# Two column tiles of eighty in place of one, node loads and result stores moved to ScalarE's queue, two loop bodies in a round

## What was changed

Bodies 1 to 19 now have two column tiles, in chunks 11 and 18. The columns are copied in chunks 0 to 7 and 8 to 15, 16 in a chunk in two halves of 8: the first as before, the second after `message`. SyncE loads the halves of a second tile. The node loads and result stores of the twice-in-a-body `finish` go from SyncE's queue to ScalarE's, between its row tiles, and each load is issued earlier than it was. The loops of SyncE, ScalarE, TensorE and VectorE run two bodies in a round, GpSimd's one; the tail's work in the middle comes one body later.

```diff
--- before.py
+++ after.py
@@ -35,7 +35,9 @@
     SC = SB * U
     BODIES = (STEPS - LAG) // SB
     assert LAG + SB * BODIES == STEPS and SC % RING == 0 and LAG % 2 == 1 and SB % 2 == 0
-    MIDDLE = BODIES // 2
+
+    MIDDLE = BODIES // 2 + 1
+    assert (MIDDLE - 1) % 2 == 0 and (BODIES - MIDDLE - 1) % 2 == 0
     AT_MIDDLE = FIRST + SC * MIDDLE
     PAIRS = RAW // 2
 
@@ -69,9 +71,9 @@
 
 
 
-    COL_U = (18,)
-    COL_AT = (range(2, 18),)
-    COL_AHEAD = (7,)
+    COL_U = (11, 18)
+    COL_AT = (range(0, 8), range(8, 16))
+    COL_AHEAD = (1, 8)
     COL_TILES, COL_LOAD = len(COL_U), 8
     COL_PART = P // len(COL_AT[0])
     assert all(len(at) * COL_PART == P and at[-1] < u for at, u in zip(COL_AT, COL_U))
@@ -382,19 +384,6 @@
             for n in range(RAW, FIRST):
                 load_next_edges(n, n % RING)
 
-            def load_part(f, k):
-                sp.dma_start(groups(x_part[k], FP, FS), nodes_of(x, f * FIN, FP, FS)).then_inc(part_in[k], 16)
-                sp.dma_start(groups(h_part[k], FP, FS), nodes_of(h_table, f * FIN, FP, FS)).then_inc(part_in[k], 16)
-
-            def load_next_part(f, k):
-                if not isinstance(f, int) or f > 1:
-                    sp.wait_ge(xh_made, f - 1)
-                load_part(f, k)
-
-            def store_result(f, k):
-                sp.wait_ge(res_ready, f + 1)
-                sp.dma_start(nodes_of(out, f * FIN, FP, FS), groups(res[k], FP, FS)).then_inc(stored[k], 16)
-
             def load_more():
                 sp.wait_ge(h_stored, 16 * (len(PIECES) + 1))
                 for e in range(2):
@@ -432,13 +421,6 @@
                             load_halves(i, COL_AHEAD.index(u))
                     if t == 0 and first:
                         load_more()
-                    elif t == 0:
-                        store_result(2 * i - 2, 0)
-                        load_next_part(2 * i - 1, 1)
-                    elif t == 2:
-                        if not first:
-                            store_result(2 * i - 1, 1)
-                        load_next_part(2 * i, 0)
 
             load_body(0)
             sp.wait_ge(col_off_made, 2)
@@ -446,13 +428,11 @@
             sp.wait_ge(half_table_stored, 16)
             sp.wait_ge(row_off_made, 2)
             load_body(1)
-            with sp.Fori(2, BODIES) as i:
-                load_body(i)
+            with sp.Fori(1, BODIES // 2) as i:
+                load_body(2 * i)
+                load_body(2 * i + 1)
             for u in range(ROW_U[0]):
                 rows_part(BODIES, u)
-            load_next_part(LOOP_FIN - 1, 1)
-            store_result(LOOP_FIN - 2, 0)
-            store_result(LOOP_FIN - 1, 1)
             for e in range(2):
                 sp.wait_ge(more_ready, e + 1)
                 sp.dma_start(nodes_of(out, MORE0[e], MP, MORE[e]), more_res[e][:, :, :]).then_inc(more_stored, 16)
@@ -608,6 +588,22 @@
                     offsets = load_offsets(mybir.EngineType.Activation, i, r, first, past)
                     fetch_rows(act, offsets, r, first, past, rows_by_act[r])
 
+            def load_part(f, k):
+                act.dma_start(groups(x_part[k], FP, FS), nodes_of(x, f * FIN, FP, FS)).then_inc(part_in[k], 16)
+                act.dma_start(groups(h_part[k], FP, FS), nodes_of(h_table, f * FIN, FP, FS)).then_inc(part_in[k], 16)
+
+            def load_next_part(f, k):
+                if not isinstance(f, int) or f > 1:
+                    act.wait_ge(xh_made, f - 1)
+                load_part(f, k)
+
+            def store_result(f, k):
+                act.wait_ge(res_ready, f + 1)
+                act.dma_start(nodes_of(out, f * FIN, FP, FS), groups(res[k], FP, FS)).then_inc(stored[k], 16)
+
+            act.wait_ge(h_stored, 16 * (len(PIECES) + 1))
+            load_part(0, 0)
+            load_part(1, 1)
             for d in (0, D):
                 act.activation(w_twice[d:d + D, :], w_pre[0:D, :], ACT.Copy).then_inc(w_twice_made, 1)
             for t in range(TURNS):
@@ -615,10 +611,23 @@
                 first, past = 4 * t * P, min(4 * (t + 1), PAIRS_OF_ROWS) * P
                 act.activation(node_cols[:, first:past], ps_n[:, 0:past - first], ACT.Copy).then_inc(nodes_swapped, 1)
 
-            act.wait_ge(h_stored, 16 * (len(PIECES) + 1))
-            with act.Fori(1, BODIES) as i:
-                for r in range(ROW_TILES):
-                    fetch_tile(i, r)
+            act.wait_ge(row_off_made, 2)
+            store_result(0, 0)
+
+            def fetch_body(i):
+                fetch_tile(i, 0)
+                load_next_part(2 * i, 0)
+                fetch_tile(i, 1)
+                store_result(2 * i - 1, 1)
+                load_next_part(2 * i + 1, 1)
+                fetch_tile(i, 2)
+                store_result(2 * i, 0)
+
+            fetch_body(1)
+            with act.Fori(1, BODIES // 2) as i:
+                fetch_body(2 * i)
+                fetch_body(2 * i + 1)
+            store_result(LOOP_FIN - 1, 1)
             flag = act.value_load(n_outside[0:1, 0:1], min_val=0, max_val=FLAG_MAX)
             with act.If(flag > 0):
                 with act.Fori(0, GT) as t:
@@ -764,8 +773,9 @@
 
             body(0)
             pe.wait_ge(w_twice_made, 2)
-            with pe.Fori(1, MIDDLE) as i:
-                body(i)
+            with pe.Fori(0, (MIDDLE - 1) // 2) as i:
+                body(2 * i + 1)
+                body(2 * i + 2)
             pe.wait_ge(out_cols, 1)
             pe.matmul(ps_cnt[0:1, 0:2], ones[:, 0:1], outside[:, :], start=True, stop=False)
             pe.matmul(ps_cnt[0:1, 0:2], ones[0:TAIL, 0:1], tail_out[:, :], start=False, stop=False)
@@ -781,8 +791,10 @@
             pe.matmul(ps_tail_n, ones[0:TAIL, :], tail_onehot[:, :], start=True, stop=True)
             pe.matmul(ps_tail_w, tail_msg[:, :], tail_onehot[:, :], start=True, stop=True).then_inc(tail_summed, 1)
             pe.wait_ge(tail_added, 2)
-            with pe.Fori(MIDDLE, BODIES) as i:
-                body(i)
+            body(MIDDLE)
+            with pe.Fori((MIDDLE + 1) // 2, BODIES // 2) as i:
+                body(2 * i)
+                body(2 * i + 1)
 
             pe.wait_ge(added, CHUNKS - LAST)
             pe.wait_ge(upd_made, LOOP_FIN)
@@ -1080,7 +1092,7 @@
             dve.wait_ge(acc_zero, 2 + len(ZEROINGS))
 
             def body(i):
-                with_cols = not isinstance(i, int)
+                with_cols = not (isinstance(i, int) and i == 0)
                 bases = {}
                 one_hot(SC * i + FIRST, FIRST)
                 for u in range(SC):
@@ -1110,8 +1122,9 @@
             columns_of_sources()
             body(0)
             dve.wait_ge(nodes_swapped, TURNS)
-            with dve.Fori(1, MIDDLE) as i:
-                body(i)
+            with dve.Fori(0, (MIDDLE - 1) // 2) as i:
+                body(2 * i + 1)
+                body(2 * i + 2)
 
             dve.wait_ge(tail_in, 16 * 4)
             step(dve.tensor_copy(tail_dst_f[:, :], tail_dst[:, :]))
@@ -1147,8 +1160,10 @@
             dve.tensor_tensor(z, z, ps_tail_w, ALU.add).then_inc(tail_added, 1)
             dve.tensor_tensor(deg, deg, ps_tail_n, ALU.add).then_inc(tail_added, 1)
             dve.wait_ge(tail_added, 2)
-            with dve.Fori(MIDDLE, BODIES) as i:
-                body(i)
+            body(MIDDLE)
+            with dve.Fori((MIDDLE + 1) // 2, BODIES // 2) as i:
+                body(2 * i)
+                body(2 * i + 1)
 
             add_window(CHUNKS - 1, CHUNKS - 1, *load_bases(CHUNKS - 1, 1))
             dve.wait_ge(more_xh_made, 2)
```

## The computation

```python
def reference(x, src, dst, edge_attr_64, W_pre, b_pre, W_up, b_up):
    h = jnp.maximum(_layernorm(x, axis=-1), 0.0)
    msg_in = jnp.concatenate([h[src], edge_attr_64], axis=1)      # [212500, 128]
    msg = jax.nn.relu(msg_in @ W_pre + b_pre)                     # [212500, 128]
    z_sum = jax.ops.segment_sum(msg, dst, num_segments=N)
    deg = jax.ops.segment_sum(jnp.ones(dst.shape), dst, num_segments=N)
    z = z_sum / jnp.maximum(deg, 1.0)[:, None]
    u = jax.nn.relu(z @ W_up + b_up) + h
    return x + jnp.where(deg[:, None] > 0, u, h)
```

## The kernel as it stood

| | before |
|---|---|
| time, median of 3 runs | 2020.79 us (2019.38 to 2029.65) |
| the profiled execution: time, span | 2019.84 us, 2018.0 us |
| granted clock, mean | 0.782 |
| TensorE matmul busy | 1573.1 us (78%) |
| TensorE weight load busy | 1373.3 us (68%) |
| VectorE busy | 1159.7 us (57%) |
| ScalarE busy | 65.3 us (3%) |
| GpSimd busy | 1503.8 us (75%) |
| DMA | 130.73 MB, mean 65 GB/s |

### One profiled run, no edit

The page is one execution under the profiler, slowest core; times in us unless marked ns, Lnnn a source line. Parts: engine busy times, 40 slices in busy tenths (PEclk is TensorE's granted clock), DMA queues, the critical chain, the costliest instruction groups (busy, mean ns, idle before and its releaser), DMA issues.

```text
span 2018.0 us, 53064 instructions
## 1 busy us (share of the span) xinstructions
PE 1573.1 (78%) x10747; PEld 1373.3 (68%) x10747; DVE 1159.7 (57%) x4635; ACT 65.3 (3%) x120; POOL 1503.8 (75%) x1593
## 2 busy tenths in 40 slices
PE   1789888888787888878878886868787877768678
PEld 0678777777676777767667675757676766667567
DVE  7456646565555556555557464646474655555556
ACT  6320000000000000000000000000000000000000
POOL 7777777777777777777777777777777777777773
PEclk9799767777777868687778687867786877787788
DMA  6333333323332323332333333232323332323231
GB/s 184 73 65 67 65 61 60 64 60 63 60 63 60 68 58 65 60 64 57 63 60 64 62 63 61 59 64 60 61 62 63 60 64 57 64 60 65 58 68 35
DMA packets 383115, 130.73 MB, mean 65 GB/s; under 512 B 353509, under 2 KB 356227, under 8 KB 382675
## 3 DMA queue, kind: packets, MB, share of 16 engines
q1 hardware_dynamic: 323830, 74.59, 17.5%
q0 software_dynamic: 50720, 52.01, 13.4%
q10 hardware_dynamic: 8208, 1.07, 0.3%
HBM read 121.08 MB, written 6.41 MB: 63 GB/s over the span
## 4 chain that ended last, share of the span: by engine, by line
SPq 62%; issue 18%; PE 11%; DVE 4%; POOL 1%; DMA 1%; ACTq 1%; ACT 1%; DVEq 0%; POOLq 0%
SPq L310 37%; SPq L302 11%; SPq L325 10%; PE bank L685 4%; PE bank L661 4%; POOL comb L495 1%; PE bank L655 1%; ACTq L310 1%; ACT nodes L560 1%; SPq L321 1%; SPq L396 1%; SPq L386 1%; PE bank L696 1%; SPq L387 1%; DMA h_part<-h_table 1%
## 5 line engine op out<-in xcount | busy, mean ns | idle before, releaser
L495 POOL DMA_INDIRECT comb<-h_table,src_idx x1524 | 1443.3, 947 | 466.3 <-issue 453.8
L685 PE MATMUL bank<-onehot,msg 128*128 128x64 f32 x3320 | 568.1, 326 | 23.9 <-DVE msg L1016 6.4
L661 PE MATMUL bank<-w_pre,comb_t 128*128 128x128 f32 x3168 | 561.4, 333 | 4.3 <-ACT comb_t L583 4.3
L685 PEld LDWEIGHTS bank<-onehot,msg 128*128 128x128 f32 x3320 | 504.4, 232 | 68.5 <-DVE msg L1016 42.2
L661 PEld LDWEIGHTS bank<-w_pre,comb_t 128*128 128x128 f32 x3168 | 498.9, 239 | 4.4 <-issue 4.4
L655 PE MATMUL bank<-ident,comb 128*128 128x128 f32 x1660 | 328.1, 333 | 201.8 <-DMA comb<-h_table,src_idx 97.9
L1010 DVE COPY comb_t<-bank 128x512 f32<-128x512 f32 x400 | 274.7, 687 | 298.4 <-PE bank L655 291.2
L1016 DVE TENSOR_TENSOR msg<-bank,b_neg 128x512 f32<-128x512 f32 x415 | 286.3, 690 | 225.0 <-PE bank L661 204.8
L655 PEld LDWEIGHTS bank<-ident,comb 128*128 128x128 f32 x1660 | 247.2, 174 | 225.4 <-issue 193.7
L696 PE MATMUL bank<-onehot,ones_half 128*1 128x64 bf16 x1660 | 129.1, 205 | 147.5 <-DVE onehot L1003 93.4
L696 PEld LDWEIGHTS bank<-onehot,ones_half 128*1 128x1 bf16 x1660 | 67.6, 86 | 245.5 <-issue 221.4
(11 more groups left out here) (134 smaller groups left out, 313.3 us busy)
## 6 DMA issues: line engine op xcount, KB each, us to landing
comb<-h_table ACTq DMA_DIRECT2D x4104, 0.2 KB
comb<-in_edge_attr_dram SPq DMA_DIRECT2D x415, 128.0 KB
comb<-h_table SPq DMA_DIRECT2D x3192, 0.2 KB
comb<-h_table,src_idx POOLq DMA_INDIRECT x1524
x_part<-in_x_dram SPq DMA_DIRECT2D x40, 75.0 KB
h_part<-h_table SPq DMA_DIRECT2D x40, 75.0 KB
out_dram<-res SPq DMA_DIRECT2D x40, 75.0 KB
nodes<-in_x_dram SPq DMA_DIRECT2D x3, 768.0 KB, 10.1
```

What stands on the lines that cost most here:

```text
L495: pool.indirect_dma_start(out=comb[k][:, j, 0:D], out_offset=None, in_=table[:, :], in_offset=bass.IndirectOffsetOnAxis(ap=index[:, j:j + ...
L661: last = pe.matmul(ps_m[k % 2][:, j * F:(j + 1) * F], comb_t[k % 2][:, j, :], w_pre[:, :], start=True, stop=True)
L685: last = pe.matmul(ps_w[k % 2][:, 0:WIN], msg[k % 2][:, j, :], onehot[k % U][:, j, :], start=(j == 0), stop=(j == J - 1))
```

## Forecast, written ahead of the run

The prediction took GpSimd's gathers to bound the kernel: 2020.8 us less 23.7 us for 19 gathers gave 1997 us, plus 3 us for VectorE and TensorE delays made 2000 us, range 1989 to 2026 us.

## On the chip

The edit cost 0.94% of the run time.

The changed kernel took 2048.56 us (median of 20 executions, 2021.19 to 2063.08) against 2019.66 us (2017.30 to 2029.65) of the kernel before, run beside it. The ratio is 1.0094, 95% interval 1.0068 to 1.0119: slower. The ratio is worked out without the executions that lie over 1.5% above the fastest of their kernel, six of the changed kernel's 20, so it is smaller than that of the medians (1.014). TensorE's clock is not the cause: the profiled execution of the slower kernel was granted more of it, 0.805 against 0.782.

A forecast was written before the change was run, and what follows sets the result against it.

The forecast's parts named there:

- GpSimd sets the pace: GpSimd's gathers bound the kernel, waiting only 11.3 us for free buffers; 19 fewer gathers save 23.7 us.
- The price of a gather: On GpSimd, 0.947 us busy plus 0.298 us issue, 1.245 us for each gather.
- 93.4 us for a body: GpSimd's 75 gathers at 1.245 us each; the saving counts in full if nothing else becomes slower than this.
- ScalarE takes six more issues for a body, which its gaps should hold: On ScalarE's queue, six added issues for a body were expected to fit its gaps; no time was added.
- That and the shorter queue of SyncE help the engines that are not the limit: VectorE loses its 68.4 us wait for node data, 3.4 us a body, and SyncE's queue shortens; neither limits.
- at most 4.2 us: VectorE's message-to-message time in a sixteen-column chunk: 2.83 us plus 0.73 of columns and up to 0.61 of reads.
- The allowance of 3 us for lagging: 3 us added to the summed time for delays where VectorE and TensorE fall behind.
- The rival named for slower: Second column group stretches low-clock chunks; VectorE and TensorE need some 96 us a body, about 2047 us; slower's chance 0.16.
- Two bodies in a round save a branch off the path: In the engines' loops, the larger round saves a branch that isn't on the path, so no gain was counted.

## Review

### Why the prediction was wrong

The forecast was 2000 us, 23.7 us saved by 19 gathers; the kernel took 2048.6 us. The main cause: with the node loads and result stores ScalarE's queue had more to issue than any other engine had work. In the changed kernel it needed 96.8 us for a body (20 chunks) without a single wait for a semaphore at a tile of single-row DMAs, while GpSimd's 75 gathers need 93.8 us. With the loads and stores put back on SyncE's queue, at their old places in a body, and the rest of the change kept, the kernel took 2016.3 us. The two pairs of kernels agree; in brackets the difference to the kernel before, measured beside each, whose median was 2019.7 to 2024.1 us:

| median us | loads and stores on SyncE | on ScalarE |
|---|---|---|
| one column tile (two bodies in a round) | 2009.9 (-13.9) | 2038.7 (+14.7) |
| two column tiles (two bodies in a round) | 2016.3 (-7.8) | 2048.6 (+28.9) |

By the differences, moving the transfers cost 29 and 37 us, and the second column tile 6 and 14 us; the 6 us are not clear of noise (ratios to the kernel before of 0.991 to 0.996 and 0.994 to 0.998), but it gained nothing by itself. The loops, the only part that paid alone, gave 14 us. The right column is less sure than the left: with one column tile and the transfers on ScalarE four of ten executions took 2011.9 to 2022.4 us, and the changed kernel's own 20 spread from 2021.2 to 2063.1.

Step by step:

- "GpSimd sets the pace", 23.7 us gained by 19 gathers. The price of a gather was right: with the loads put back, the last gather began 23.4 us sooner than before the change. That it sets the end was wrong. It was read from GpSimd's small waits for buffers, but ten buffers let GpSimd run ahead, so its own waits stay small for some thousand microseconds while another engine is slower. The saving was to count in full as long as nothing needed more than 93.4 us for a body; SyncE needed 96.1 already in the kernel before, and waited 0.8 us between 300 and 1900 us. The page of before gave SyncE's queue 62% of the chain of waits, and the prediction passed over it.
- "ScalarE takes six more issues for a body, which its gaps should hold" is the step that failed and set the sign. ScalarE is busy for 3% by the page, as issues don't count. Counted by its instructions it had about 4 us of waits in a body before the change. The six issues, 0.35 to 0.42 us each, took 3.3 us with the gaps at them, by the timeline; the 216 row issues grew from 334.6 to 350.2 ns apart on average (against the kernel with the transfers put back; the reads of offsets between them left out), 3.4 us more; half a loop turn, 1.3 us, was saved. That is 5.4 us more work for a room of 4, and a body went from 95.3 us (1810.0 us for its rows of 19 bodies) to 96.8. With four rows of each tile handed from ScalarE to SyncE the kernel took 2035.9 us: ScalarE then had waits again, 72 us between 300 and 1900 us, but SyncE's had gone from 89 to 5.
- "That and the shorter queue of SyncE help the engines that are not the limit": VectorE's wait for node data (68.4 us) did go, and it bought nothing, as the transfers' new queue was the limit.
- VectorE: "at most 4.2 us" for a chunk with sixteen columns, below GpSimd's 4.67. In the changed kernel's trace, the 157 such chunks in which VectorE waited for no other engine took 3.5 to 5.3 us, median 4.0, and 71 of them over 4.2: the sum left out the read of the windows' places, once in about four chunks, and the chunks with it took 4.6 us (median). The allowance of 3 us for lagging was too small: in the kernel with the transfers on SyncE, the drain behind the last gather was 46.8 us against 26.4 before the change, and 28.4 us once the second eight columns were one instruction without reads of places (2016.3 to 2003.0 us).
- The rival named for slower, these columns, was put at 2047 us, and the kernel took 2048.6. That is luck: with the transfers on ScalarE, making the second eight columns one instruction left the median at 2036.3 us, so the columns account for some 12 to 17 us of the distance to the kernel before, and most of it is the transfers'.
- "Two bodies in a round save a branch off the path": wrong. A turn of the loop left each of SyncE and ScalarE idle for 2.4 to 3.1 us in the kernel before, and SyncE's queue was on the path. With only the larger round the kernel took 2009.9 us against 2023.8, SyncE's last row began 21.3 us sooner (1976.1 us), and the last gather didn't move (1992.4 us). The Trainium skill, Runtime: NRT & Kernel Launch, "Instruction fetch mechanics", says that a taken branch whose target lies outside the fetched window forces a fetch before execution goes on; the gap in every turn agrees with it, though no run here parts that fetch from other causes.

The Trainium skill, DMA: Bandwidth & Descriptors, "Issuing engines are not separate DMA queues", says that initiating DMAs on several engines saves only the sequencer's time to initiate them, "usually small relative to the DMA itself". Here many small issues add up to all the time that two engines have: 72 rows of 0.2 KB cost ScalarE 28 us, while the 16 DMA engines are busy for a third of the time. How long one such DMA itself takes is in no row here.

What stays open: kernels with the transfers on ScalarE have executions in a lower group (2011.9 to 2022.4 us with one column tile, 2015.4 to 2019.9 us with two and the second eight columns in one instruction), and no profile is of one of them. So it isn't known what is different there, nor whether ScalarE's row issue keeps its 214 ns. Open too is how much the earlier places of the loads in a body add to what their new queue costs.

### What to carry to other kernels

Busy time says nothing of a queue that issues small DMAs: before work is moved to it, add up its issues, reads and loop turns for a round and subtract from the period; the few microseconds left are its room. Where buffers are deep, an engine that rarely waits needn't set the end: compare the periods of all engines, and read the chain of waits first. Where engines lie close together (before the change 95.2 us a body for GpSimd, 96.1 for SyncE, 95.3 with 4 of waits for ScalarE), taking work from one may gain nothing until the others have been relieved as well, and relieving the queue in the chain (here by a larger loop round) can pay alone.

### What was not expected of the hardware

- A single-row DMA issue on ScalarE took 214 ns (median) in the four kernels whose ScalarE queue carried only rows, and 235 ns in the four where it also carried the 75 KB loads and stores; it went back to 214 ns when they were moved back. On SyncE it was 225 to 228 ns in the kernels of both kinds. Why is open.
- The turn of a loop on SyncE or ScalarE cost 2.4 to 3.2 us (3.1 to 3.9 on ScalarE where it issued 68 rows), with one body or two in a round, so a round of double length halves its cost for a body.
